# Masking keys past the length by one more row in the stacks of a cross-attention kernel

### What does this kernel compute?

```python
q, k, v = split_heads(layernorm(x), Wq), split_heads(ctx, Wk), split_heads(ctx, Wv)
scores = einsum('bhqd,bhkd->bhqk', q, k) / sqrt(8)
mask = arange(128)[None, None, None, :] >= lens[:, None, None, None]   # lens are 96 to 128
attn = softmax(where(mask, -1e9, scores), axis=-1)
x = x + merge_heads(attn @ v) @ Wo.T
expert = argmax(feats @ centroids.T)      # feats = layernorm(x)
x = x + alpha * y[expert] + (1 - alpha) * feats
```

### What was edited?

The mask becomes a row of the stacks. `q_stack` gets a row of ones and `k_stack` a row with 0 for a key within the length and -2^30 for one past it, so that both matmuls add it. The mask is computed once as a 32 x 128 array, written to DRAM (`mask_scr`), and read back into each half stack by a fourth DMA. The load of the first context row, the copy over the masked keys, the scaling of the values and the column of `keep` are gone. Waits on the stacks count 64 in place of 48 for each half.

```diff
-    MROWS = SROWS + 3
+    KROWS = SROWS + 1
+    MROWS = KROWS + 3
+    NEVER = -float(1 << 30)
...
+            sp.dma_start(len_i[:, :], lens_dram.rearrange("(b o) -> b o", o=1)).then_inc(s["lens_in"], 16)
...
             def load_ctx(c):
                 src = ctx_dram[bass.ds(CB * c, CB)]
                 sp.dma_start(ctx_in[:, :, :], src.rearrange("b t d -> t b d")).then_inc(s["ctx_in_s"], 16)
-                sp.dma_start(ctx_first[:, :, :], src[:, 0:1, :].rearrange("b o d -> o b d").broadcast_to([P, CB, D])).then_inc(s["ctx_in_s"], 16)
...
                 sp.dma_start(k_stack[r][0:SROWS, :, columns], k_scr.rearrange("(s i) c t -> (i c) s t", i=16)[:, :, columns]).then_inc(s["stack_in"], 16)
+                two = mask_scr[bass.ds(CB * c + 2 * half, 2)].rearrange("b t -> (b t)")
+                sp.dma_start(k_stack[r][SROWS:KROWS, :, columns], two.rearrange("(o p n) -> o p n", o=1, p=1).broadcast_to([1, NPAIR, 2 * S])).then_inc(s["stack_in"], 16)
...
-                pool.memset(q_stack[i][:, :, :, :].rearrange("p a b t -> p (a b t)").bitcast(F32), 0.0).then_inc(s[f"stack_init{i}"], 1)
+                flat = q_stack[i][:, :, :, :].rearrange("p a b t -> p (a b t)").bitcast(F32)
+                pool.memset(flat[0:SROWS], 0.0).then_inc(s[f"stack_init{i}"], 1)
+                pool.memset(flat[SROWS:KROWS], ONE_ONE).then_inc(s[f"stack_init{i}"], 1)
+                pool.wait_ge(s[f"stack_init{i}"], 2)
+
+            def values_constants(i):
+                pool.memset(v_blk[i][:, :], 0.0).then_inc(s["v_zero"], 1)
+                pool.wait_ge(s["v_zero"], i + 1)
+                pool.memset(v_at(i, None, VW + DH, QUAD), 1.0).then_inc(s["v_init"], 1)
+                pool.wait_ge(s["v_init"], i + 1)
...
-            def keep_columns(c, buf):
...
-                pool.tensor_copy(v_at(buf, None, VW + DH, QUAD).rearrange("p (b h) w -> p b h w", h=H),
-                                 keep[:, bass.ds(CB * c, CB)].unsqueeze(2).unsqueeze(3).broadcast_to([P, CB, H, DH])).then_inc(s["keep_cols"], 1)
...
+            act.wait_ge(s["mask_step"], 2)
+            act.dma_start(mask_scr, mask16[:, :]).then_inc(s["mask_written"], 16)
...
-                                           ACT.Copy, scale=keep[:, bass.ds(CB * (k - 1) + b, 1)]).then_inc(s["v_ready"], 1)
+                                           ACT.Copy).then_inc(s["v_ready"], 1)
...
-            def mask_ctx(c):
-                dve.tensor_copy(mask_chunk[:, :], masked_i[:, bass.ds(CB * c, CB)]).then_inc(s["mchunk"], 1)
-                dve.wait_ge(s["mchunk"], 6 + c)
-                dve.wait_ge(s["ctx_in_s"], 32 * (c + 1))
-                dve.copy_predicated(ctx_in[:, :, :], mask_chunk[:, :].unsqueeze(2).broadcast_to([P, CB, D]), ctx_first[:, :, :]).then_inc(s["ctx_ready"], 1)
...
             x_stats(0, 0, 2 * CB)
-            mask_ctx(0)
             x_scales(0, 0, 2 * CB)
...
-                    if more and pos == 15:
-                        dve.wait_ge(s["cT_done"], k + 1)
-                        mask_ctx(k + 1)
...
-                            last = pe.matmul(s_bank[:, pos % 2, j, :], q_stack[(r + 1) % 2][0:SROWS, pr, j % 2, S * b:S * (b + 1)],
-                                             k_stack[(r + 1) % 2][0:SROWS, pr, S * b:S * (b + 1)], start=True, stop=True)
+                            last = pe.matmul(s_bank[:, pos % 2, j, :], q_stack[(r + 1) % 2][0:KROWS, pr, j % 2, S * b:S * (b + 1)],
+                                             k_stack[(r + 1) % 2][0:KROWS, pr, S * b:S * (b + 1)], start=True, stop=True)
```

More of the change, by code:

```diff
@@ L82, in xattn_ffn_kernel @@
         k_scr = nc.dram_tensor("k_scr", (P, NT, TOK), BF16, kind="Internal").ap()
+        mask_scr = nc.dram_tensor("mask_scr", (B, S), BF16, kind="Internal").ap()
         m_scr = nc.dram_tensor("m_scr", (96, S), BF16, kind="Internal").ap()
@@ L95, in xattn_ffn_kernel @@
         ctx_in = sb("ctx_in", [P, CB, D])
-        ctx_first = sb("ctx_first", [P, CB, D])
-        mask_chunk = sb("mask_chunk", [P, CB], I32)
         xn = sb("xn", [P, CB, D])
@@ L130, in xattn_ffn_kernel @@
         lens_f = sb("lens_f", [P, B])
-        key_id = sb("key_id", [P, 1])
+        len_i = sb("len_i", [B, 1], I32)
+        len_f = sb("len_f", [B, 1])
+        len_some = sb("len_some", [B, 1])
+        key_row = sb("key_row", [B, S])
+        mask_row = sb("mask_row", [B, S])
+        mask16 = sb("mask16", [B, S], BF16)
         nonempty = sb("nonempty", [P, B])
-        masked_f = sb("masked_f", [P, B])
-        masked_i = sb("masked_i", [P, B], I32)
-        keep = sb("keep", [P, B])
         w1_stage = [sb(f"w1_stage{i}", [P, FC, D]) for i in range(4)]
@@ L210, in xattn_ffn_kernel @@
         rank_ps = misc[:, 480:480 + CB * E]
-        names = ("weights_in ident_done x_in x_first lens_in ctx_in_s wt_done wt_copied const_done mask_done "
-                 "stats_done ln_step ln_pow rstd_ready vare_ready ln_done xn_ready ctx_ready mchunk xT_done q_done cT_done k_done xT_ready ctxT_ready "
-                 "q_hi k_hi q_rest_r k_rest_r q_mid k_mid q_lo k_lo keep_cols v_done v_ready scr_written "
+        names = ("weights_in ident_done x_in x_first lens_in ctx_in_s wt_done wt_copied const_done mask_step mask_written "
+                 "stats_done ln_step ln_pow rstd_ready vare_ready ln_done xn_ready lens_step xT_done q_done cT_done k_done xT_ready ctxT_ready "
+                 "q_hi k_hi q_rest_r k_rest_r q_mid k_mid q_lo k_lo v_done v_ready scr_written "
                  "stack_in s_done max_done m_hi m_rest1 m_mid m_rest2 mp_ready mt_done mT_ready m_written m_in "
                  "st_done exp_done pv_done otraw_ready oq_done zinv_ready on_ready onT_done onT_ready "
-                 "wo_done x1_done out_done0 out_done1 out_done2 out_done3 stack_init0 stack_init1 ones_init v_init pool_turn sp_turn "
+                 "wo_done x1_done out_done0 out_done1 out_done2 out_done3 stack_init0 stack_init1 ones_init v_zero v_init pool_turn sp_turn "
                  "vec_in b2_in w_in0 w_in1 w_in2 w_in3 w1t_done w2t_done w1raw_ready w2T_ready beta_done w1T_ready b1_ready "
@@ L266, in _, with load_stack @@
                 load_expert(sp, e)
-            def load_stack(r, half, columns):
+            def load_stack(c, r, half, columns):
                 q_rows = q_scr.rearrange("(s i d) c t -> i (d c) s t", i=2, d=DH)
@@ L281, in step @@
                         sp.wait_ge(s["st_done"], SLOTS * (k - 2))
-                    sp.wait_ge(s["stack_in"], 96 * (k - 1) + 48)
+                    sp.wait_ge(s["stack_in"], 128 * (k - 1) + 64)
                     sp.sem_inc(s["sp_turn"])
-                    load_stack((r + 1) % 2, 1, slice(TOK // 2, TOK))
+                    load_stack(k - 1, (r + 1) % 2, 1, slice(TOK // 2, TOK))
                 if not known or k < NCH - 1:
@@ L290, in step @@
                     if not (known and k == 0):
-                        sp.wait_ge(s["stack_in"], 96 * k)
+                        sp.wait_ge(s["stack_in"], 128 * k)
                     for ready, scr, (lo, hi), parts, (first, end) in (("q_hi", q_scr, (0, 3), q_parts, (0, 1)),
@@ L307, in step @@
                     if known and k < 2:
-                        sp.wait_ge(s[f"stack_init{r}"], 1)
+                        sp.wait_ge(s[f"stack_init{r}"], 2)
+                        sp.wait_ge(s["ones_init"], r + 1)
+                        sp.wait_ge(s["mask_written"], 16)
                     sp.sem_inc(s["sp_turn"])
-                    load_stack(r, 0, slice(0, TOK // 2))
+                    load_stack(k, r, 0, slice(0, TOK // 2))
             step(0, 0)
@@ L361, in deviations @@
                 pool.tensor_tensor(rstd[:, bs], x_vare[:, bs], neg_half[:, bs], ALU.pow).then_inc(s["ln_pow"], 1)
-            pool.iota(key_id[:, :], pattern=[[0, 1]], base=0, channel_multiplier=1,
+            pool.iota(key_row[:, :], pattern=[[1, S]], base=0, channel_multiplier=0,
                       allow_small_or_imprecise_dtypes=True).then_inc(s["const_done"], 1)
@@ L374, in _ @@
             deviations(0, slice(0, 2 * CB))
-            pool.memset(v_blk[0][:, :], 0.0).then_inc(s["v_init"], 1)
+            values_constants(0)
             def constants():
-                pool.memset(v_blk[1][:, :], 0.0).then_inc(s["v_init"], 1)
+                values_constants(1)
                 stack_constants(1)
@@ L455, in step @@
                     low_part(k, q_parts, q_rest, "q_mid", "q_lo")
-                if not known or 1 <= k <= NCH:
-                    keep_columns(k - 1, (r + 1) % 2)
                 if not known or k < NCH:
@@ L541, in max_rows @@
                 act.wait_ge(s["m_written"], 16 * (2 * c + half + 1))
-                act.dma_start(q_stack[buf][SROWS:MROWS, :, :, 2 * S * half:2 * S * (half + 1)].rearrange("p s i t -> p (s i) t"),
+                act.dma_start(q_stack[buf][KROWS:MROWS, :, :, 2 * S * half:2 * S * (half + 1)].rearrange("p s i t -> p (s i) t"),
```

(16 more changed lines are left out.)

### What does the profiler show before the change?

The page is one execution under the profiler, slowest core; times in us unless marked ns, Lnnn a source line. Parts: engine busy times, 40 slices in busy tenths (PEclk is TensorE's granted clock), DMA queues, the critical chain, the costliest instruction groups (busy, mean ns, idle before and its releaser), DMA issues. The chain is left out here.

```text
span 404.3 us, 10335 instructions
## 1 busy us (share of the span) xinstructions
PE 305.0 (75%) x3079; PEld 245.5 (61%) x3079; DVE 259.1 (64%) x832; ACT 210.5 (52%) x521; POOL 154.0 (38%) x184
## 2 busy tenths in 40 slices
PE   1372798796887887859988988989421999999991
PEld 0242588574565565637756666755221999899990
DVE  5237544586388388556888898964560667667671
ACT  2250434385384484546675765667101677667660
POOL 5263510020043047106436163436581154454442
PEclk9985856599699699897999999999655899999997
DMA  4798977236445457455467554010134233333310
GB/s 119 151 273 213 285 230 180 55 80 202 98 114 169 95 102 216 115 147 145 137 178 183 159 146 137 6 59 10 49 106 145 79 101 81 106 102 94 103 38 1
DMA packets 68759, 50.64 MB, mean 125 GB/s; under 512 B 8337, under 2 KB 63934, under 8 KB 68720
## 3 DMA queue, kind: packets, MB, share of 16 engines
q1 hardware_dynamic: 59984, 40.25, 38.6%
q0 software_dynamic: 2864, 6.50, 4.8%
q10 hardware_dynamic: 5872, 3.42, 2.9%
HBM read 29.62 MB, written 21.06 MB: 125 GB/s over the span
## 5 line engine op out<-in xcount | busy, mean ns | idle before, releaser
L909 DVE TENSOR_REDUCE neg_max<-s_bank 128x4 f32<-128x512 f32 x128 | 86.9, 685 | 35.9 <-PE s_bank L1143 34.8
L558 ACT ACTIVATE e_ring<-st_bank 128x512 f32<-128x512 f32 x128 | 75.1, 597 | 44.5 <-PE st_bank L1133 31.7
L1143 PE MATMUL s_bank<-k_stack,q_stack 96*128 96x128 bf16 x512 | 54.1, 234 | 14.1 <-DMA k_stack<-k_scr 12.1
L1133 PE MATMUL st_bank<-q_stack,k_stack 99*128 99x256 bf16 x256 | 51.8, 286 | 16.0 <-DMA q_stack<-m_scr 13.4
L482 POOL DMA_INDIRECT out_dram<-xn,q_stack x40 | 39.5, 987 | 52.9 <-DVE xn L1021 41.8
L1143 PEld LDWEIGHTS s_bank<-k_stack,q_stack 96*128 96x128 bf16 x512 | 42.5, 106 | 21.9 <-DMA k_stack<-k_scr 9.7
L440 POOL TENSOR_TENSOR q_parts<-q_rest,q_parts 128x512 bf16<-128x512 f32 x8 | 9.3, 1158 | 92.7 <-ACT q_parts L569 92.7
L1291 PE MATMUL pv_bank<-w_stage 128*128 128x128 f32 x320 | 42.8, 277 | 0.7 <-DVE w_stage L996 0.7
L1112 PE MATMUL pv_bank<-e_ring,v_blk 128*32 128x128 f32 x1024 | 43.0, 288 | 0.0
L1291 PEld LDWEIGHTS pv_bank<-w_stage 128*128 128x128 f32 x320 | 39.1, 192 | 1.5 <-DVE w_stage L996 1.1
L644 ACT ACTIVATE w_rawT<-w1T 128x512 f32 x40 | 25.2, 631 | 27.2 <-issue 19.8
(11 more groups left out here) (177 smaller groups left out, 583.0 us busy)
## 6 DMA issues: line engine op xcount, KB each, us to landing
q_stack<-q_scr SPq DMA_DIRECT2D x32, 192.0 KB, 3.6
k_stack<-k_scr SPq DMA_DIRECT2D x16, 384.0 KB, 5.3
q_stack<-routed SPq DMA_DIRECT2D x40, 130.0 KB, 2.1
q_scr<-q_parts SPq DMA_DIRECT2D x8, 384.0 KB, 8.3
k_scr<-k_parts SPq DMA_DIRECT2D x8, 384.0 KB, 6.3
ctx_in<-in_ctx_dram SPq DMA_DIRECT2D x8, 256.0 KB, 3.2
ctx_first<-in_ctx_dram SPq DMA_DIRECT2D x8, 256.0 KB, 8.8
w_stage<-in_L_ffn_W_dram SPq DMA_DIRECT2D x8, 256.0 KB, 5.6
```

The lines of the kernel that those rows point to most:

```text
L558: act.activation(e_ring[:, pos % 4], st_bank[:, pos % 2], ACT.Exp).then_inc(s["exp_done"], 1)
L909: dve.tensor_reduce(neg_max[:, (pos // 4) % 2, SG * (pos % 4):SG * (pos % 4 + 1)], s_bank[:, pos % 2], AX.X, ALU.max, negate=True).then_in ...
L1133: last = pe.matmul(st_bank[:, pos % 2, 2 * j:2 * j + 2, :], k_stack[r][0:MROWS, 2 * g + j, S * b:S * (b + 1)], q_stack[r][0:MROWS, 2 * g + ...
L1143: last = pe.matmul(s_bank[:, pos % 2, j, :], q_stack[(r + 1) % 2][0:SROWS, pr, j % 2, S * b:S * (b + 1)], k_stack[(r + 1) % 2][0:SROWS, pr ...
```

### What were the times without the change?

| | before |
|---|---|
| time, median of 3 runs | 406.96 us (401.59 to 408.88) |
| the profiled execution's own time | 406.1 us |
| its span | 404.3 us |
| PE busy | 305.0 us (75%) |
| DVE busy | 259.1 us (64%) |
| ACT busy | 210.5 us (52%) |
| POOL busy | 154.0 us (38%) |
| granted TensorE clock, mean | 0.87 |
| queue q1 (SyncE's), 59984 packets | 40.25 MB, 38.6% of 16 engines' span |

### What was expected?

The bound was taken to be attention's ring: query and key parts go to DRAM and return as stacks before scores and the next projections. 406.96 - 3.8 - 2 - 15 + 2 = about 388 us, 8 in 10 between 376 and 399.

### Faster or slower?

Change in run time: -7.6%.

| | before | after |
|---|---|---|
| time, median | 407.92 us (401.59 to 410.25, 4 runs) | 374.03 us (372.42 to 374.27, 4 runs) |
| ratio after to before | | 0.9243, 95% interval 0.913 to 0.9357 |
| the profiled execution's own time, its span | 406.1, 404.3 us | 372.42, 370.7 us |
| PE, DVE, ACT, POOL busy | 305.0, 259.1, 210.5, 154.0 us | 289.3, 259.9, 207.6, 157.7 us |
| granted TensorE clock, mean | 0.87 | 0.904 |

Executions of one kernel scatter: in this document ratios compare only the faster runs of each kernel (those within 1.5% of its fastest), medians take all runs, and of the profiled executions only that of the kernel with the broadcast put back (401.37 us) is one of its slower runs.

The account below looks back on a forecast made before the run.

Parts of the forecast that it names:

- the broadcast holds up the scratch writes: Attention stage, each chunk: the 256 KB broadcast holds the shared DMA engines some 5.6 us longer, just ahead of the scratch writes.
- five boundaries give back 3 us each: Between attention steps: of TensorE's two waits, 4.0 us together, 3 us come back in five boundaries, 15 us.
- the start gives 3.8 us: Kernel start: normalisation scales at 10.9 instead of 14.7 us, 3.8 us less; the extra 3.51 us memset delays nothing.
- the first stack comes about 2 us earlier: First chunk's stack, which stood behind the second broadcast: about 2 us less.
- the mask rows cost 2 us: Mask rows landing behind the key stack: perhaps 0.5 us each in eight boundaries, partly hidden, take 2 us back.
- The way in which it could have been slower: Broadcast kept only idle engines busy; mask rows land 2 us late in eight boundaries: 419 us; slower by over 2%: 0.04.

### Why was the prediction right in direction and short in size?

The prediction was faster, 388 us from 406.96, with 376 to 399 as its range. Measured were 374.03 us against 407.92, a ratio of 0.9243 (0.913 to 0.9357): about 34 us by the medians, 31 by the ratio, where 19 were forecast. The median lies 2 us below the range; the ratio applied to 406.96 us gives 376.2 us, at its very edge.

**The main cause.** The load that broadcast the first context row is gone. With that load alone put back into the changed kernel it takes 400.88 us (0.9826 of the time before); with that load alone taken from the kernel before, whose masked keys then get other values, it takes 372.55 us (0.9195). Within one execution of the changed kernel with the load put back, the five steps that hold it take 29.0 us each and the one that does not takes 24.7 us; without the load these steps take 24.0 and 24.1 us. The masking by a row of the stacks made this load unnecessary; by itself it brings about 2% (404.58 to 400.88 us with the load in both).

**Step: the broadcast holds up the scratch writes, and these hold up the ring in which a chunk's query and key parts go to DRAM and come back as stacks. Right.** With it a scratch write of the query parts took 8.3 us to land, without it 3.5 us. The mechanism behind it is narrower than bytes: a plain load of the same shape, bytes and packets, whose partitions read different rows, left the kernel at 371.85 us. So the cost lies in 128 partitions that read the same row. While it was on its way the DMA engines together moved 56 to 109 GB/s in four slices of 1 us, at a mean busy share of 0.26 to 0.40, with the writes behind it; without it the writes ran at 314 to 370 GB/s. Where in the memory or the engines the repeated reads are held up, no run here shows. How many engines they occupy was not measured either, only that it isn't few alone: a second load of 124 partitions of different rows, which go over fewer engines by the rule below, cost 10 us (382.16 us) and let the writes pass, and the broadcast over 124 partitions took 407.23 us with a different trace, the engines at a share of 0.99 in between and then a tail of 3 us at a share near 0.3. The Trainium skill (DMA: Bandwidth & Descriptors, section on why a DMA increments its semaphore by 16) says that a load runs on the largest number of engines up to 16 that divides the slowest dimension of both sides, which makes 4 of 124 and 16 of 128; the tail at 0.27 to 0.32 of 16 engines agrees with 4, and the difference between the traces of the two broadcasts with the rule; that the broadcast over 128 partitions ran on 16 engines is argued and not shown, as its share of 0.26 to 0.40 would also fit a few.

**Step: five boundaries give back 3 us each, 15 us. This term failed: it was 6.5 us each, 32.7 us.** I priced a boundary between two attention steps by the two waits that TensorE shows there, 2.22 and 1.75 us, and called 3 us of them recoverable. That is the wrong measure of a ring, for two reasons. First, what the ring gets back is the landing of the last scratch write: in the step to chunk 4, from the end of its issue to the issue of the stacks it took 149.58 to 156.18 = 6.6 us before and 127.55 to 129.62 = 2.1 us after, 4.5 us less. Second, behind the wait the clock was down: after 4 us in which TensorE worked 1.14 us, the granted clock stood at 0.50 and the way from the turning of the next chunk to its first query part took 5.18 us; with no wait it stays at 1.00 and takes 2.87 us, 2.3 us less. The two add up to 6.8 us; the smaller stretches between take 0.6 us back, and the step as a whole got shorter by 6.2 us (29.6 to 23.4), against 6.5 us as the mean of five. The division differs from step to step: in the step to chunk 6 the clock was at 0.98 before, and 5.3 us came back all the same (28.8 to 23.5 us). Both signs were in the trace of the kernel before: clocks below 1.00 in steps with a broadcast (0.88 from 127 to 156 us), and the one step without a broadcast, 22.2 us long where the four ahead of it took 29 to 30.

**Step: the start gives 3.8 us, since the extra memset on GpSimd is hidden. Wrong: it gave 0.5 us.** The wait for the broadcast did go, but GpSimd's second memset (3.51 us for one partition, as long as for 96) was not hidden by ending in time. While it ran, VectorE's TENSOR_SCALAR operations of 0.13 to 0.27 us stood for 3.4 to 3.5 us, until the memset had ended at 9.34 us, and the statistics of the normalisation began at 9.69 in place of 6.49 us. Without that memset (the row of ones is left at zero, so that the mask has no effect) the scales end at 11.4 in place of 15.06 us in the kernel before, 3.7 us earlier where 3.8 were forecast, and the kernel takes 367.68 us, by the medians 6 us less than the changed kernel (0.9154 against 0.9243 of the time before, or 4 us). The same memset for the second buffer, at 30.4 us, held VectorE up once more. The Trainium skill (SBUF — State Buffer, section on its two separate sides) has a rule for this: VectorE and GpSimd share a pair of ports that one of them locks for a whole instruction, where VectorE's runs in a mode that uses two ports, or has two inputs in SBUF while GpSimd's reads SBUF. The trace agrees: a TENSOR_SCALAR took 3.43 us with the memset and 0.27 us without, while a TENSOR_TENSOR, begun at 30.42 us beneath the same kind of memset, took 0.18 us.

**Step: the first stack comes about 2 us earlier. Too small.** It came 5.7 us earlier, 0.5 us of it from the start, so this term was 5.2 us. With the start the forecast was 3.8 + 2 = 5.8 us, and that the two together hit 5.7 is luck: two misses that cancel. Only 3.9 us were left at chunk 1.

**Step: the mask rows cost 2 us. Neither shown nor excluded.** The changed kernel with the broadcast put back is 2% faster than the one before (0.9826, 0.9728 to 0.9924), which prices all of the rest, the rows included, at a few us of gain; the kernel before without its broadcast (0.9195) and the changed one (0.9243) can't be told apart. In the trace of the changed kernel one wait of TensorE ends with the mask row, 5.3 us at the first stack; from 55 to 250 us there is none. The rows were not tried alone.

**The way in which it could have been slower** needed a broadcast that only kept idle engines busy. The 27 us that came back when it was put back exclude that.

### What carries over to other kernels?

Look for loads whose partitions read the same address: one of 256 KB, repeated 128 times over four rows, cost 29 us by the medians (26 by the ratios) in eight uses where a plain load of that size cost nothing measurable, and the row that shows it is a low share of the DMA engines at a time when writes are queued. In a ring of write, read back and compute, price a delay by what the ring gets back from issue to landing, and add the stretch at the lower clock behind the stall, not only the wait that TensorE shows. And a memset on GpSimd that ends before GpSimd's next work need not be free: see what VectorE does meanwhile, and whether its operations last longer than elsewhere.

### What did the runs show of the hardware that I had not expected?

- Repeated reads of the same rows are slow: 256 KB in 8.5 us to landing against 4.0 us for different rows, at equal packets and bytes.
- Making such a load narrower, 124 partitions for 128, did not help: 407.23 us against 400.88 (1.012 against 0.9826 of the time before).
- A memset of one partition on GpSimd takes as long as one of 96 partitions of the same length, 3.51 us. A TENSOR_SCALAR on VectorE (0.27 us alone) lasted until it ended (3.43 us); a TENSOR_TENSOR of 0.18 us was not held up.
